# Row maxima carried by two DMAs per half batch, their parts made and transposed earlier in the step, and the last value blocks copied out by VectorE

**Profile.** The page is one execution under the profiler, slowest core; times in us unless marked ns, Lnnn a source line. Parts: engine busy times, 40 slices in busy tenths (PEclk is TensorE's granted clock), DMA queues, the critical chain, the costliest instruction groups (busy, mean ns, idle before and its releaser), DMA issues.

```text
span 753.6 us, 12396 instructions
## 1 busy us (share of the span) xinstructions
PE 647.7 (86%) x4649; PEld 373.4 (50%) x4649; DVE 559.4 (74%) x880; ACT 444.7 (59%) x735; POOL 332.6 (44%) x288
## 2 busy tenths in 40 slices
PE   3649999997889968999998889884986999999975
PEld 2227666776544435667666545442432444444322
DVE  5898999997236468999997428786778998876711
ACT  3838899997211258989998322344235555556663
POOL 5354666663003066666664042342005766552331
PEclk9968999999979999999999979996896999999998
DMA  6400000000000000000000000134300000000010
GB/s 200 129 0 1 2 1 1 2 1 1 1 1 0 0 2 1 1 1 3 1 1 2 1 0 1 42 100 111 84 1 2 2 2 3 2 2 3 2 45 14
DMA packets 17190, 14.51 MB, mean 19 GB/s; under 512 B 6210, under 2 KB 15212, under 8 KB 17132
## 3 DMA queue, kind: packets, MB, share of 16 engines
q1 hardware_dynamic: 17132, 13.73, 6.4%
HBM read 6.19 MB, written 1.05 MB: 10 GB/s over the span
## 4 chain that ended last, share of the span: by engine, by line
PE 40%; issue 5%; DVE 5%; POOL 4%; ACT 3%; SPq 2%; DMA 1%; ACTq 0%; POOLq 0%; DVEq 0%
PE pE L1432 4%; PE pB L1412 3%; PE pC L1286 3%; PE pB L1242 2%; PE pE L1325 2%; PE pC L1207 2%; SPq L327 2%; PE pA L1218 1%; PE pE L1211 1%; PE pA L1388 1%; PE pB L1296 1%; PE pA L1310 1%; PE pE L1267 1%; PE pA L1311 1%; PE pA L1392 1%
## 5 line engine op out<-in xcount | busy, mean ns | idle before, releaser
L376 POOL TENSOR_TENSOR arena<-arena 128x512 f32<-128x512 f32 x64 | 85.4, 1355 | 116.5 <-ACT arena L591 65.6
L385 POOL TENSOR_TENSOR rn<-ss,mhalf 128x16 f32<-128x16 f32 x32 | 104.8, 3275 | 14.4 <-DVE ss L874 11.5
L668 ACT ACTIVATE arena<-pB 128x512 f32<-128x512 f32 x156 | 75.6, 524 | 36.6 <-PE pB L1412 36.2
L452 POOL TENSOR_SCALAR_AFFINE_SELECT arena<-arena 128x256 f32<-128x256 f32 (+1 forms) x96 | 46.2, 506 | 94.7 <-ACT arena L668 80.2
L1286 PEld LDWEIGHTS pC<-arena 128*128 128x128 f32 x512 | 60.4, 193 | 16.5 <-ACT arena L551 16.3
L1286 PE MATMUL pC<-arena 128*128 128x128 f32 x512 | 65.6, 281 | 2.1 <-ACT arena L551 2.0
L1242 PE MATMUL pB<-identf,arena 128*128 128x128 f32 x256 | 38.0, 296 | 23.6 <-DVE arena L910 22.8
L1019 DVE TENSOR_REDUCE nm<-pA 128x2 f32<-128x1024 f32 (+1 forms) x64 | 51.2, 817 | 8.4 <-PE pA L1392 8.1
L547 ACT ACTIVATE arena<-pB 64x512 f32<-64x512 f32 x64 | 37.9, 592 | 31.5 <-PE pB L1242 30.9
L1432 PE MATMUL pE<-arena 128*9 128x256 f32 (+2 forms) x640 | 48.9, 383 | 5.9 <-POOL arena L452 3.1
L528 ACT ACTIVATE arena<-pC,b1e_sb 128x512 f32<-128x512 f32 (+1 forms) x24 | 16.4, 683 | 63.0 <-PE pC L1207 63.0
(11 more groups left out here) (238 smaller groups left out, 1507.4 us busy)
## 6 DMA issues: line engine op xcount, KB each, us to landing
arena<-arena SPq DMA_DIRECT2D x48, 128.0 KB, 2.4
arena<-wqkv SPq DMA_DIRECT2D x2, 768.0 KB, 5.0
x_tok<-x SPq DMA_DIRECT2D x4, 256.0 KB, 3.9
out<-lru_out SPq DMA_DIRECT2D x4, 256.0 KB, 2.3
arena<-nmT SPq DMA_DIRECT2D x48, 4.0 KB
arena<-w SPq DMA_DIRECT2D x2, 341.0 KB
rope_sb<-rope SPq DMA_DIRECT2D x1, 512.0 KB, 3.9
arena<-wo SPq DMA_DIRECT2D x2, 256.0 KB
```

The source lines that it names most:

```text
L376: pool.tensor_tensor(ropeA[:, v].rearrange("p (h d) -> p h d", h=HEADS), raw[:, g % 2, v].rearrange("p (h d) -> p h d", h=HEADS), table[:, ...
L385: pool.tensor_tensor(rn[:, g % 2, :], ss[:, g % 2, :], mhalf[:, :], ALU.pow).then_inc(s("rn_done"), 1)
L452: pool.affine_select(v, v, [[0, v.shape[1]], [1, P]], ALU.is_ge, zero, base=0, channel_multiplier=-1).then_inc(s("e_masked"), 1)
L668: act.activation(slot[:, a, lo:hi], pB[:, a, 0:hi - lo], ACT.Exp).then_inc(s("e_done"), 1)
```

**Old kernel.**

| | us |
|---|---|
| median of 3 runs (755.27 to 755.96) | 755.35 |
| the profiled execution | 755.27 |
| its span, first to last instruction | 753.6 |
| PE busy | 647.7 (86%) |
| DVE busy | 559.4 (74%) |
| ACT busy | 444.7 (59%) |
| POOL busy | 332.6 (44%) |
| step k = 0 begins, from the start of the span | 528.56 |

**Computes.**

```python
# layer 1, the last part of the program
scores = q @ k.T / sqrt(8)                 # 4 batches, 16 heads, 512 x 512
attn = softmax(where(causal, scores, -inf))
out1 = (attn @ v) @ Wo
# beside it
gate, up = q4(xn) @ q4(Wg).T, q4(xn) @ q4(Wu).T      # 352 columns each
out2 = q4(silu(gate) * up) @ q4(Wd).T
x = x + out1 + out2
```

**Patch.** It has five parts, which all lie in the loop over k.

1. The three bf16 parts of the maxima are laid out by (tile, head parity, part, head) in place of (tile, part, head). So the rows of one head parity lie together after the transposition, and two DMAs of 12 rows each carry what six DMAs of 4 rows carried. The waits for them change from 96 to 32.
2. GpSimd's `maxima_in_parts(g)` stands ahead of `quantised_hidden` in the steps that have both.
3. TensorE's `rounded_maxima` stands in the middle of the step, behind `key_scores` of p = 1, and no longer at its end; ScalarE's `drain_maxima` stands behind the exponentials of p = 1 of the same step, and no longer at the start of the next.
4. GATED is written out as 3, 3, 3, 3, 2, 2 tiles with an empty place in step 4, so that the first transposition fits between tile 12 and tile 13.
5. For e of 26 and more, that is for the last five value blocks (h = 11 to 15), the copy of the block to SBUF is made by VectorE and not by ScalarE. It stands directly ahead of the reciprocal and the product of the same block in VectorE's list.

```diff
-GATED = [[t for t in range(TILES) if t * LAG // TILES == k] for k in range(LAG)] + [[]] * 64
+GATED = ((0, 1, 2), (3, 4, 5), (6, 7, 8), (9, 10, 11), (12, None, 13), (14, 15)) + ((),) * 64
...
-                    for k in range(3):
-                        row = 64 * a + 8 * k + PARTS
-                        sp.dma_start(q_pack[row:row + 1, 4 * half:4 * half + 4, b * SEQ:(b + 1) * SEQ],
-                                     nmT[k * HH + a:(k + 1) * HH:2, g % 2, :]).then_inc(s(f"nm_packed{g}"), 16)
+                    row = 64 * a + PARTS
+                    sp.dma_start(q_pack[row:row + 17:8, 4 * half:4 * half + 4, b * SEQ:(b + 1) * SEQ],
+                                 nmT[12 * a:12 * a + 12, g % 2, :]).then_inc(s(f"nm_packed{g}"), 16)
...
             for e in range(PAIRS1):
-                u = (e + LAG - QUANT_AT) // 2 - 1
+                k = e + LAG
+                if k % 4 == 0 and 1 < k // 4 <= HALVES:
+                    maxima_in_parts(k // 4 - 1)
+                u = (k - QUANT_AT) // 2 - 1
                 if e % 2 == 0 and 0 <= u < UNITS:
                     quantised_hidden(u)
-                if e % 4 == 2 and e // 4 + 1 < HALVES:
-                    maxima_in_parts(e // 4 + 1)
...
             def drain_values(e):
-                if e >= 5 and e % 2 == 1:
+                if 5 <= e < TAIL and e % 2 == 1:
...
             def drain_maxima(k):
-                if k % 4 == 1 and 1 <= k // 4 <= HALVES:
+                if k % 4 == 0 and 1 <= k // 4 <= HALVES:
...
-                drain_maxima(k)
-                for t in GATED[k]:
+                for n, t in enumerate(GATED[k]):
+                    if n == 1:
+                        drain_maxima(k)
+                    if t is None:
+                        continue
...
                     if p == 1:
                         drain_tokens(k)
+                        drain_maxima(k)
...
                     b, hg = divmod(h, GROUPS)
+                    if e >= TAIL:
+                        dve.wait_ge(s("pv_ps"), h + 1)
+                        dve.wait_ge(s("oaugT_ps"), h)
+                        dve.tensor_copy(oaug, pE[:, 0, :]).then_inc(s("oaug_done"), 1)
                     dve.wait_ge(s("oaugT_ps"), h + 1)
...
-                    if k > 4:
+                    if k >= 4 and t % 2:
                         pe.wait_ge(s("nmT_done"), 1)
...
                     if u == 2:
                         normalised_values(k)
+                        rounded_maxima(k)
                     if u == 4:
                         gate_and_up(k, 2)
-                        rounded_maxima(k)
+                        gate_and_up(k, 3)
                         transposed_values(k)
```

More of the change, by code:

```diff
@@ L218, in network @@
         nm = sb("nm", [P, 2, TPB, H1])
-        nm_res = sb("nm_res", [P, TPB, HH])
-        nm_parts = sb("nm_parts", [P, TPB, 3, HH], bf16)
+        nm_res = sb("nm_res", [P, TPB, 2, HH // 2])
+        nm_parts = sb("nm_parts", [P, TPB, 2, 3, HH // 2], bf16)
         nmT = sb("nmT", [3 * HH, 2, SEQ], bf16)
@@ L430, in maxima_in_parts @@
                     pool.wait_ge(s("nmT_ps"), g)
-                src = nm[:, b % 2, :, HH * half:HH * (half + 1)]
-                pool.tensor_copy(nm_parts[:, :, 0, :], src).then_inc(s("nm_h"), 1)
+                src = nm[:, b % 2, :, HH * half:HH * (half + 1)].rearrange("p t (j a) -> p t a j", a=2)
+                pool.tensor_copy(nm_parts[:, :, :, 0, :], src).then_inc(s("nm_h"), 1)
                 pool.wait_ge(s("nm_h"), g + 1)
-                pool.tensor_tensor(nm_res[:, :, :], src, nm_parts[:, :, 0, :], ALU.subtract).then_inc(s("nm_r"), 1)
+                pool.tensor_tensor(nm_res[:, :, :, :], src, nm_parts[:, :, :, 0, :], ALU.subtract).then_inc(s("nm_r"), 1)
                 pool.wait_ge(s("nm_r"), g + 1)
-                pool.tensor_copy(nm_parts[:, :, 1, :], nm_res[:, :, :]).then_inc(s("nm_m"), 1)
+                pool.tensor_copy(nm_parts[:, :, :, 1, :], nm_res[:, :, :, :]).then_inc(s("nm_m"), 1)
                 pool.wait_ge(s("nm_m"), g + 1)
-                pool.tensor_tensor(nm_parts[:, :, 2, :], nm_res[:, :, :], nm_parts[:, :, 1, :], ALU.subtract).then_inc(s("nm_l"), 1)
+                pool.tensor_tensor(nm_parts[:, :, :, 2, :], nm_res[:, :, :, :], nm_parts[:, :, :, 1, :], ALU.subtract).then_inc(s("nm_l"), 1)
             zero = pool.to_reg(0.0)
@@ L640, in drain_maxima @@
                     if g >= 2:
-                        act.wait_ge(s(f"nm_packed{g - 2}"), 96)
+                        act.wait_ge(s(f"nm_packed{g - 2}"), 32)
                     act.activation(nmT[:, g % 2, :], nmT_bank, ACT.Copy).then_inc(s("nmT_done"), 1)
@@ L1029, in _ @@
                         for t in GATED[k][i - 1:i] if i >= 1 else ():
-                            hidden_values(t)
+                            if t is not None:
+                                hidden_values(t)
+                    for t in GATED[k][3:]:
+                        hidden_values(t)
                 if k == LAG:
@@ L1448, in transposed_values @@
                         pe.wait_ge(s("out_done"), b)
-                    pe.wait_ge(s("nmT_done"), min((k - 1) // 4, HALVES))
+                    pe.wait_ge(s("nmT_done"), min(k // 4, HALVES))
                     for i in range(TPB):
@@ L1467, in gate_and_up @@
                 for t in GATED[k][i:i + 1]:
+                    if t is None:
+                        return
                     if t >= 2:
                         pe.wait_ge(s("up_mul"), t - 1)
-                    if k > 4:
+                    if k >= 4 and t % 2:
                         pe.wait_ge(s("nmT_done"), 1)
@@ L1484, in rounded_maxima @@
                     if g == 0:
-                        pe.wait_ge(s("up_mul"), GATED[k][-1] + 1)
+                        pe.wait_ge(s("up_mul"), GATED[k][0])
                     if e >= 6:
@@ L1488, in rounded_maxima @@
                     for i in range(TPB):
-                        mm = pe.transpose(nmT_bank[:, i * P:(i + 1) * P], nm_parts[:, i, :, :].rearrange("p a h -> p (a h)"), identb[:, :])
+                        mm = pe.transpose(nmT_bank[:, i * P:(i + 1) * P], nm_parts[:, i, :, :, :].rearrange("p a k j -> p (a k j)"), identb[:, :])
                     mm.then_inc(s("nmT_ps"), 1)
@@ L1503, in _ @@
                 if probs and e % 4 == 0:
-                    pe.wait_ge(s(f"nm_packed{e // 4}"), 96)
+                    pe.wait_ge(s(f"nm_packed{e // 4}"), 32)
                 for u in range(5):
```

**Effect.** The edit saved 0.78% of the run time.

The changed kernel takes 749.59 us (median of 4 runs, 748.21 to 751.25), the kernel before 755.47 (4 runs, 755.27 to 755.96). The ratio is 0.9922, 95% interval 0.9900 to 0.9944: 5.9 us faster, where the forecast was 8.3 us. The profiled execution took 750.08 us, its span 748.2, against 755.27 and 753.6.

The account below looks back on a forecast made before the run. The prediction took PE's instruction list to bound the loop over k, so gains come from PE's idle time. Its terms, 1.9 + 1.05 + 1.2 + 1.45 + 2.9 - 1.15 + 1.15 - 0.2 = 8.3 us, gave 747.0 from 755.27, range 744.3 to 751.0.

Parts of the forecast that it names:

- Steps 0 to 6: Start of the loop: regrouped tiles and fewer DMAs start step 6 at 561.5 and not 563.41, gain 1.9 us.
- Step 8: PE's 3.1 us wait for POOL's parts goes, 1.55 us come back; gain 1.05 after a clock deduction, bounds 0 to 3.1.
- The clock: Around steps 8 and 9: 0.5 us taken off, as more work falls under 1.2 GHz if it rises at the same moment.
- Steps 12 to 20: Steps 12, 16 and 20: 0.4 of each 0.65 us wait for POOL's parts comes back, gain 1.2 us.
- Two DMAs, steps 26 and 30: Four issues fewer on SP's path, so PE's waits for the DMAs there go whole, gain 1.45 us.
- Steps 33 and 34: Tail: earlier DMA landing and DVE's copy of block 11 start step 34 at 722.25, gain 2.9 us, bounds 1.2 to 3.2.
- Step 35: Tail: DVE's copy of block 12 queues behind the residual addition, so PE's value product starts later, loss 1.15 us.
- step 37: Tail: DVE is free for the copy, so PE's wait of 1.57 us becomes about 0.4, gain 1.15 us.
- no hold: Rival, chance 0.16: DVE is not held longer by POOL and the clock costs nothing in steps 8 to 20; 745.1 us.
- slow DMA: Rival, chance 0.04: the 12-row DMA is worked off by one engine row after row; 763 us at 8 us landing.
- DVE paces: Rival, chance 0.16: DVE's 1.07 us delay is never caught up, steps 8 to 20 give nothing; 750.25 us.
- The tail gives little: Rival, chance 0.12: the waits of steps 33 and 37 were for POOL, not ACT's copy, and stay; 749.15 us.

**Why the prediction was right and wrong.**

The sign and the range held, and so did the mechanism but for the clock; the forecast of 747.0 was 2.6 us low. By its own terms, from t0 (before less after):

- *Steps 0 to 6*, said 1.9, came 1.52 (34.85 and 33.33). Tile 13 waits 0.33 us for the copy (said 0.4), and step 6 starts 4.92 us behind step 5, as worked out from tile 15's product (561.5 less 556.6); the 0.80 us that PE waits there for DVE lie in it. Of what is missing 0.27 us arise in step 0, ahead of every edit: step 1 starts at 7.39 from t0 and not at 7.12, as the clock comes up 4.6 us after t0 and not 3.9.
- *Step 8*, part p = 1 of step 9: said 1.55, came 1.40 (53.36 and 50.44, less 1.52). The hold on line 777 is as forecast. That the first small operation would be held for longer too, 1.38 us (line 771) for 0.50 (line 767 before), was missed.
- *The clock*, said 0.5: **this is the step that failed.** From there to step 12 it is 2.62 us longer (16.32 and 18.94). The prediction took the clock to come up "at the same moment as now". But part of PE's wait has only moved, from POOL's parts to DVE's reduction, and behind this wait the clock stays low; it comes up at 588 and not at 583.5. Step 8's term is so -1.22 and not +1.05, outside its bounds of 0 to 3.1. The prediction's own sign of failing, a new wait for DVE in steps 9 to 22, is what came, in step 9.
- *Steps 12 to 20*, said 1.2, came 0.81, 0.27 each. Of the missing 0.13 each, 0.11 is the hold on the small operations, as both runs without it on the path show.
- *Two DMAs, steps 26 and 30*, said 1.45, came 1.41.
- *Steps 33 and 34*, said 2.9, came 2.60. The wait is 0.62 us and not 0.3: a DMA of 12 rows issues in 0.698 us and not 0.573 and lands in 1.91 and not 1.7. The other end of the bound, 3.4, was far off.
- *Step 35*, said -1.15, came -1.21; *step 37*, said 1.15, came 1.08; the last copies, said -0.2, came -0.20.
- *Without a term*: the last product ran at 1.00 and not at 0.50 (1.16 for 2.08 us), 0.92 us gained; the loop began 0.34 us later. The 0.92 us are luck: nothing in the prediction stands for them, and without them the profiled executions would lie 4.3 us apart.

These add up to 1.52 - 1.22 + 0.81 + 1.41 + 2.60 - 1.21 + 1.08 - 0.20 + 0.92 - 0.34 = 5.37, against 5.19 between the profiled executions. By parts, of the 4.79 us by which the last product starts sooner from t0 (219.36 and 214.57): the two DMAs 3.3 us and the copies 0.3, each by its own run; what is left, 1.2 us, goes to the order on POOL, the transposition in mid step and the new GATED together, which no run took one by one.

Of the rivals, "no hold" fell, and so did the slow DMA. "DVE paces" was half right: DVE's list does hold PE in step 9, but through the held operations, which lie ahead of the reduction; take them off the path and 4.05 us come back, far more than the 1.07 us that the rival counted. Its 750.25 lies nearer to the 749.59 measured than the forecast does, and that the low clock lasts longer was part of it. "The tail gives little" fell with the run with the copies by ScalarE: the wait of step 33 is for the copy. But it was right in that the copies bring little in all, 0.3 us.

Left open: why the last product meets the full clock in one version and half in another with the same waits ahead of it (0.91, 0.81, 0.68 and 0.69 us in the changed kernel, the same within 0.01 with block 12 on ScalarE); what spreads the start of the loop over 2.8 us; and how long the clock stays low behind a wait. In the kernel before PE waited 3.10 us in step 8, until 580.12, and the clock was up 3.4 us later; in the changed kernel it waited 1.89 us, until 579.34, and the clock was up 8.8 us later. Both waits began at 0.50. The runs show that the second wait is what keeps the clock down there, not why it does so for longer.

**What to carry to other kernels.**

When a wait of PE is removed, look for what it hid on the next engine, and price the wait that stays with the clock behind it: here 1.9 us of idle time cost 4.4 to 5.2, and 3.3 us cost 7. That price goes by the place and not by the length alone: behind the 3.10 us of the kernel before, p = 1 of step 9 to step 12 took 16.32 us, only 0.7 more than the 15.60 at full clock. An operation that can be held by another engine belongs behind the work that PE waits for, not ahead of it; moving three small operations behind one reduction was worth nothing before the change and 4 us after it. A mid-step transposition needs what it waits for to be made first: with the parts late it cost 21 us.

**What the runs showed of the hardware.**

A DMA of 12 rows of 1 KB between SBUF and SBUF lands in 1.91 us, one of 4 rows in 1.69; each issue takes SP 0.70 us against 0.57. Line 326 alone in the changed kernel (ns min/median/max of one issue), and the last of its DMAs in the chain of waits:

```profile
L326 SPq DMA_DIRECT2D arena<-nmT x16: 698/698/843, 555.8 to 718.4; - x16
```

```profile
718.44 1.91 DMA arena<-nmT
```

Three times the rows thus cost 0.2 us of landing. The Trainium skill's fixed part of about 2.0 us (DMA: Bandwidth & Descriptors, section Anatomy of one DMA) is fitted for DMAs that GpSimd issues; the 1.91 us here, of a DMA that SP issued, are nearer to it than to the 1.7 that the prediction took.

A DVE operation of 44 columns, 0.22 us alone, was held for as long as 1.38 us by one of POOL's. And dummy products in PE's idle time kept the clock at 1.00 to 576 us; with them and nine more in step 9 the last product started 2.2 us sooner from t0 (212.41 for 214.57, 0.28 of it from step 0), though the nine delayed the work that they stood ahead of by 1.5.
